# Other order of the first loads in a recommender tower, and xk of its first layer selected by TensorE

**Profile.** How to read it: one execution, slowest core, us unless ns; L and a number is a source line. 1 busy time by engine, 2 the same in 40 slices (tenths; PEclk the granted TensorE clock), 3 DMA queues, 4 the chain that set the end, 5 groups by cost and what they waited for, 6 DMA issues and landing times. The chain is left out here.

```text
span 687.1 us, 9217 instructions
## 1 busy us (share of the span) xinstructions
PE 604.1 (88%) x3394; PEld 221.1 (32%) x3394; DVE 580.8 (85%) x541; ACT 353.0 (51%) x550; POOL 502.2 (73%) x360
## 2 busy tenths in 40 slices
PE   3113687899999997999999999999999999989998
PEld 3001542232223422343224322432243224423344
DVE  7000926899999998999999999999999999979993
ACT  0000026555557546666566656754675467636861
POOL 6773004396898889888888898889888987566770
PEclk9999979999999999999999999999999999999999
DMA  5120399979923996299729981899089926992000
GB/s 126 21 22 3 67 222 234 223 135 242 244 46 36 240 225 167 28 217 213 210 23 201 214 230 14 179 230 235 13 169 228 215 55 135 238 210 70 1 2 1
DMA packets 89039, 95.95 MB, mean 140 GB/s; under 512 B 59829, under 2 KB 67794, under 8 KB 88994
## 3 DMA queue, kind: packets, MB, share of 16 engines
q1 hardware_dynamic: 78594, 91.23, 60.6%
q0 software_dynamic: 7552, 1.95, 3.0%
q10 hardware_dynamic: 2848, 2.18, 1.1%
HBM read 91.92 MB, written 3.94 MB: 140 GB/s over the span
## 5 line engine op out<-in xcount | busy, mean ns | idle before, releaser
L934 DVE TENSOR_TENSOR z<-xk,x0rep 128x1024 f32<-128x1024 f32 x460 | 526.3, 1216 | 39.0 <-ACT xk L733 15.1
L650 PE MATMUL acc<-z,w_sb 128*64 128x512 f32 x1840 | 438.4, 601 | 20.0 <-DVE z L934 17.6
L482 POOL TENSOR_TENSOR z_pool<-x0rep,xk_copy 128x1024 f32<-128x1024 f32 x116 | 275.6, 2378 | 106.5 <-DMA x0rep<-x_rows 54.4
L429 POOL DMA_INDIRECT emb<-tbl,idx x236 | 225.8, 957 | 62.0 <-issue 56.2
L650 PEld LDWEIGHTS acc<-z,w_sb 128*64 128x64 f32 x1840 | 125.9, 137 | 299.2 <-issue 173.2
L761 ACT ACTIVATE xk<-xk_copy 32x1024 f32<-32x1024 f32 x128 | 130.4, 1019 | 96.1 <-DVE z L934 90.3
L650 PE MATMUL acc<-z_pool,w_sb 128*64 128x512 f32 x464 | 119.6, 593 | 0.3 <-POOL z_pool L482 0.3
L772 ACT ACTIVATE xk_copy<-acc 64x512 f32<-64x512 f32 x128 | 75.2, 588 | 2.4 <-PE acc L650 1.2
L892 DVE TENSOR_TENSOR x0rep<-xk,line_of 125x1280 f32<-125x1280 f32 (+1 forms) x20 | 26.1, 1373 | 52.1 <-PE xk L577 52.1
L595 PE MATMUL acc<-x0rep 125*32 125x128 f32 (+1 forms) x368 | 23.9, 330 | 51.2 <-issue 51.2
L754 ACT ACTIVATE xk<-lay 128x1024 f32<-128x1024 f32 x16 | 16.4, 1028 | 81.5 <-DVE z L934 29.1
(11 more groups left out here) (54 smaller groups left out, 127.2 us busy)
## 6 DMA issues: line engine op xcount, KB each, us to landing
x0rep<-x_rows SPq DMA_DIRECT2D x128, 512.0 KB
lay<-x_rows SPq DMA_DIRECT2D x32, 512.0 KB
emb<-tbl,idx POOLq DMA_INDIRECT x236
squares<-x_rows SPq DMA_DIRECT2D x16, 128.0 KB
x_rows<-emb SPq DMA_DIRECT2D x7, 256.0 KB
x_rows<-emb SPq DMA_DIRECT2D x9, 128.0 KB
w_wrap<-w ACTq DMA_DIRECT2D x4, 128.0 KB, 2.9
w_sb<-w ACTq DMA_DIRECT2D x8, 64.0 KB
```

The costliest lines, as they stand in the source:

```text
L429: pool.indirect_dma_start(out=emb[:, i % 2, m, :], out_offset=None, in_=tables[m], in_offset=bass.IndirectOffsetOnAxis(ap=idx[:, i, m:m + ...
L482: pool.tensor_mul(z_pool[:, (count - 1) % POOL_RING, :], x0rep[:, g % X0_GROUPS, slot, :], xk_copy[:, side, :]).then_inc(z_pool_ready, 1)
L650: mm = pe.matmul(bank[c * H:(c + 1) * H, :], w[:, tile, :], src[:, c * COLS:(c + 1) * COLS], start=(k == 0), stop=last)
L934: dve.tensor_mul(z[:, (count - 1) % RING, :], xk[:, bank, :], src).then_inc(z_ready, 1)
```

**Old kernel.**

- median of 3 runs: 685.71 us (682.89 to 689.28)
- the profiled execution's own time: 689.01 us, span 687.1 us
- PE busy: 604.1 us (88%)
- DVE busy: 580.8 us (85%)
- ACT busy: 353.0 us (51%)
- POOL busy: 502.2 us (73%)
- moved by DMA: 95.95 MB, mean 140 GB/s

**Task.**

```python
e = stack([tbl_m[ids[:, m]] for m in range(32)], axis=1)      # (1024, 32, 16)
x0 = xk = e
for W in (W0, W1, W2):                                         # (32, h, 64)
    xk = relu(einsum('bmd,bhd,mhk->bkd', x0, xk, W))
    outs.append(sum(xk, axis=2))
z = concatenate(outs, axis=1)                                  # (1024, 192)
h = relu(concatenate([z, dense_ctx], 1) @ W_top1 + b_top1)
y = relu(h @ W_top2 + b_top2) @ W_top3
```

**Modification.** Side A of the first tile no longer loads the two layouts `lay`. It loads 48 rows of `x0_rows` once into `squares`, and TensorE makes both layouts in `xk` by eight matmuls with a 0/1 matrix `select` (made by two iotas on GpSimd and one compare on VectorE); ScalarE squares the first 32 rows afterwards. The four rounds of `keep_busy` ahead of the first product are gone. The gathers of the first tile come in three groups, and its rows are saved in four transfers, not five. Of the 16 loads of W0, nine stay where they were on SyncE's queue, two follow the first saves, and five go to ScalarE's queue behind `take_picked(0)`. The loads of W1's wrapped part come two rounds later, and those of W2 are split: two pairs and two pairs around the last rounds, the wrapped part in phase 0. The squares of side Bs are loaded after slot 3 of side A. In later tiles the second layout is loaded right behind the first, and the loads of Bs go ahead of the small transfers of the top network.

```diff
@@ constants
-FIRST_GATHERS = [[m for m in GATHERED[0] if m < X_ROWS - M], [m for m in GATHERED[0] if m >= X_ROWS - M]]
-
-FIRST_SAVES = 5
+
+LAST_ROWS = 21
+FIRST_GATHERS = [[m for m in GATHERED[0] if m < X_ROWS - M], [m for m in GATHERED[0] if m >= LAST_ROWS],
+                 [m for m in GATHERED[0] if X_ROWS - M <= m < LAST_ROWS]]
+FIRST_SAVES = 4
+
+W0_LOADS = (9, 2)
+SELECTED = ((0, 0, A),)
...
@@ SyncE
-            for t in range(TILES0):
-                for q in range(P // M):
...
+            load_w0(sp, 0, W0_LOADS[0])
...
-                sp.dma_start(squares[0:M, side, :],
-                             bass.AP(x0_rows, columns(i, side), [[PITCH, M], [1, WIDE]])).then_inc(rows_in[side], 16)
+                rows = X_ROWS if (i, 0, side) in SELECTED else M
+                sp.dma_start(squares[0:rows, side, :],
+                             bass.AP(x0_rows, columns(i, side), [[PITCH, rows], [1, WIDE]])).then_inc(rows_in[side], 16)
...
+                selected = (i, 0, side) in SELECTED
+                if i > 0 or (selected and side == A):
+                    load_rows(i, side)
+                if not selected:
+                    load_lay(i, side, 0)
                 if i > 0:
-                    load_rows(i, side)
-                load_lay(i, side, 0)
+                    load_lay(i, side, 1)
                 for slot in range(SLOTS):
...
                     load_x0(i, side, slot)
-                    if slot == 1:
+                    if slot == 1 and i == 0 and not selected:
                         load_lay(i, side, 1)
-                    if slot == 2 and i == 0:
-                        load_rows(i, side)
+                    if slot == 3 and (i, side) == (0, A):
+                        load_rows(0, Bs)
...
             sp.wait_ge(gathered_first[0], 16 * len(FIRST_GATHERS[0]))
-            save_x0(0, 0, 16, 0, saved_first)
+            save_x0(0, 0, X_ROWS - M, 0, saved_first)
             save_x0(0, 0, X_ROWS - M, M, saved_first)
-            sp.wait_ge(picked_out, 2)
-            save_x0(0, 21, 28, 21, saved_first)
-            sp.wait_ge(picked_out, 3)
+            load_w0(sp, W0_LOADS[0], sum(W0_LOADS))
             sp.wait_ge(gathered_first[1], 16 * len(FIRST_GATHERS[1]))
-            save_x0(0, 16, 21, 16, saved_first)
-            save_x0(0, 28, 32, 28, saved_first)
+            sp.wait_ge(picked_out, len([j for j, _ in PICKS if j == 0]))
+            save_x0(0, LAST_ROWS, M, LAST_ROWS, saved_first)
+            sp.wait_ge(gathered_first[2], 16 * len(FIRST_GATHERS[2]))
+            save_x0(0, X_ROWS - M, LAST_ROWS, X_ROWS - M, saved_first)
             sp.wait_ge(saved_first, 16 * FIRST_SAVES)
             load_side(0, A)
...
                 load_side(i, A)
+                load_side(i, Bs)
                 if i > 1:
...
-                load_side(i, Bs)
@@ TensorE
+            def select_rows(n, layout):
+
+                i, _, side = PHASES[n]
+                pe.wait_ge(rows_in[side], 16 * (i + 1))
+                for c in range(BLOCKS):
+                    for half in range(2):
+                        op = pe.matmul(xk[halves[half], layout, c * COLS:(c + 1) * COLS], select[:, layout, halves[half]],
+                                       squares[:, side, c * COLS:(c + 1) * COLS], start=True, stop=True)
+                op.then_inc(xk_ready[layout], 1)
+
             pe.wait_ge(w1_in, 16 * 12)
-            pe.wait_ge(gathered_first[-1], 16 * len(FIRST_GATHERS[-1]))
-            keep_busy(4, top)
+            pe.wait_ge(constants, 3)
+
+            pe.wait_ge(matched, 4 * len(PICKS))
+            for layout in range(len(E_SHIFT)):
+                select_rows(0, layout)
@@ ScalarE
             take_picked(0)
-            act.wait_ge(w1_wrap_in, 32)
-            load_w(w1_sb, w1_wrap, WRAP, w1_in, WRAPPED)
+            act.wait_ge(w0_twice_in, 32)
+            load_w0(act, sum(W0_LOADS), TILES0 * P // M)
             take_picked(1)
             make_wrap(w2_wrap, w2, w2_wrap_in)
             act.wait_ge(cleared, 1)
             act.dma_start(w0d_sb[0:M, :], w0d).then_inc(w0d_in, 16)
             take_picked(2)
-            load_w(w2_sb, w2.tensor, TILES, w2_in, STRAIGHT)
-            act.wait_ge(w2_wrap_in, 32)
-            load_w(w2_sb, w2_wrap, WRAP, w2_in, WRAPPED)
+            act.wait_ge(w1_wrap_in, 32)
+            load_w(w1_sb, w1_wrap, WRAP, w1_in, WRAPPED)
             take_picked(3)
-            act.dma_start(in3[H:K3, :], ctx_t[:, 0:P]).then_inc(ctx_in, 16)
+            load_w(w2_sb, w2.tensor, TILES, w2_in, STRAIGHT[:2])
             take_picked(4)
+            load_w(w2_sb, w2.tensor, TILES, w2_in, STRAIGHT[2:])
...
+            def square_selected(n):
+
+                for turn in range(TURNS):
+                    act.wait_ge(xk_ready[turn], n + 1)
+                i, _, side = PHASES[n]
+                square(i, side)
+
             def fill_first(n):
+                if PHASES[n] in SELECTED:
+                    return
...
                 fill_second(n)
+                if n == 0:
+                    act.wait_ge(w2_wrap_in, 32)
+                    load_w(w2_sb, w2_wrap, WRAP, w2_in, WRAPPED)
+                    act.dma_start(in3[H:K3, :], ctx_t[:, 0:P]).then_inc(ctx_in, 16)
```

More of the change, by code:

```diff
@@ L199, in build @@
         picked_sb = sb("picked_sb", [P, 2, P])
+        select = sb("select", [P, len(E_SHIFT), P])
         layer_out = sb("layer_out", [P, OUTS, COLS])
@@ L294, in build, with lays_before, load_w0 @@
         block = stack.enter_context(nc.Block())
+        def lays_before(i, side):
+            return sum((j, 0, side) not in SELECTED for j in range(i + 1))
         def copied_before(n):
             return sum(PHASES[m][1] < 2 for m in range(n + 1))
+        def load_w0(queue, lo, hi):
+            here_by = [0 * ROTATIONS[V], 0 * ROTATIONS[W], ROTATIONS[V], 0 * ROTATIONS[X]]
+            there_by = [ROTATIONS[V], ROTATIONS[W], ROTATIONS[W], ROTATIONS[X]]
+            for t, q in [divmod(n, P // M) for n in range(lo, hi)]:
+                shift = int(there_by[t][q] - here_by[t][q])
+                r = (shift - 1) // 2
+                first = 0 if shift % 2 == 0 else 1
+                start = int(first - here_by[t][q]) % M
+                rows = w0_twice[q].rearrange("n (r t k) -> (n r) t k", r=M, t=TILES0)[start:start + M, t, :]
+                tiles = w0_sb[r::PER_GROUP, 0:TILES0:TILES0 - 1, :] if shift % 2 == 0 else w0_sb[r::PER_GROUP, 1:3, :]
+                queue.dma_start(tiles, rows.rearrange("(g e) k -> g e k", e=2)).then_inc(w0_in, 16)
         def load_lines(queue, g):
@@ L318, in _ @@
             sp.wait_ge(w0_twice_in, 32)
-            here_by = [0 * ROTATIONS[V], 0 * ROTATIONS[W], ROTATIONS[V], 0 * ROTATIONS[X]]
-            there_by = [ROTATIONS[V], ROTATIONS[W], ROTATIONS[W], ROTATIONS[X]]
-            for t in range(TILES0):
-                for q in range(P // M):
[L323 to L329, removed]
+            load_w0(sp, 0, W0_LOADS[0])
             def save_x0(i, lo, hi, row, done):
@@ L375, in load_side @@
                     load_x0(i, side, slot)
-                    if slot == 1:
+                    if slot == 1 and i == 0 and not selected:
                         load_lay(i, side, 1)
-                    if slot == 2 and i == 0:
-                        load_rows(i, side)
+                    if slot == 3 and (i, side) == (0, A):
+                        load_rows(0, Bs)
+                    if slot == 3 and (i, side) == (0, A) and (0, 0, Bs) in SELECTED:
+                        load_rows(0, Bs)
             sp.wait_ge(gathered_first[0], 16 * len(FIRST_GATHERS[0]))
-            save_x0(0, 0, 16, 0, saved_first)
+            save_x0(0, 0, X_ROWS - M, 0, saved_first)
             save_x0(0, 0, X_ROWS - M, M, saved_first)
-            sp.wait_ge(picked_out, 2)
-            save_x0(0, 21, 28, 21, saved_first)
-            sp.wait_ge(picked_out, 3)
+            load_w0(sp, W0_LOADS[0], sum(W0_LOADS))
             sp.wait_ge(gathered_first[1], 16 * len(FIRST_GATHERS[1]))
-            save_x0(0, 16, 21, 16, saved_first)
-            save_x0(0, 28, 32, 28, saved_first)
+            sp.wait_ge(picked_out, len([j for j, _ in PICKS if j == 0]))
+            save_x0(0, LAST_ROWS, M, LAST_ROWS, saved_first)
+            sp.wait_ge(gathered_first[2], 16 * len(FIRST_GATHERS[2]))
+            save_x0(0, X_ROWS - M, LAST_ROWS, X_ROWS - M, saved_first)
             sp.wait_ge(saved_first, 16 * FIRST_SAVES)
@@ L440, in _ @@
                       allow_small_or_imprecise_dtypes=True).then_inc(counted, 1)
+            for n, first in enumerate(E_SHIFT):
+                pool.iota(select[:, n, :].rearrange("p (g e) -> p g e", e=PER_GROUP), [[2, GROUPS], [2, PER_GROUP]],
+                          base=first, channel_multiplier=-1, allow_small_or_imprecise_dtypes=True).then_inc(counted, 1)
             pool.wait_ge(idx_first_in, 16)
@@ L719, in square @@
                 act.activation(of_side, of_side, ACT.Square).then_inc(squares_ready, 1)
```

(19 more changed lines are left out.)

**After the run.** The kernel now needs 1.2% less time.

The changed kernel took 676.73 us, median of 10 runs (674.15 to 678.69), against 684.51 us before, median of 10. The ratio is 0.9879, with a 95% interval of 0.9852 to 0.9905: 8.3 us less. The profiled executions lie further apart, 674.71 us against 689.01 us: the one of before is near its kernel's slowest time (689.28 us) and the one of after near its fastest.

The account below looks back on a forecast made before the run. The prediction took the serial start as the bound, with TensorE and VectorE nearly full afterwards unless transfers at 219 GB/s fall behind. Phase 0 ending 8 us earlier, less 2.5 us given back, made 5.5 us: 680.0 us, range 675 to 685.5.

Parts of the forecast that it names:

- the likeliest outcome: Whole kernel: time within 1% of before, chance 0.56; faster by over 1% had 0.38, slower by over 1% 0.06.
- The picks end near 90, the first z comes near 93, phase 0 ends near 99: Start of the first tile: fewer W2 loads ahead of rounds 3 and 4 let phase 0 end 8 us earlier.
- Five W0 loads on ScalarE: Between picking rounds 0 and 1: 5.6 us at 1.12 us each, against some 2.6 before; side A's loads start near 84.6.
- The selection: Eight selecting matmuls ahead of the first product: 5.4 us at a clock of about 0.63; half of them free the first z.
- The wait for the third z goes: Phase 0: the 4.18 us wait for the third slot vanishes, as three slots and the rows have landed or nearly so.
- the 8 us: Start: the forecast gain at the end of phase 0, near 99 instead of 107.05, before anything is given back.
- 4.5 us less traffic pays, while transfers run near their limit: Side A's loads: two 0.52 MB layouts fewer, 0.07 MB of rows more, 4.5 us less traffic at 219 GB/s.
- Side Bs gives back 2 to 3 us: After phase 0: Bs needs its second layout and third slot some 8 us sooner, its transfers come only 3 to 4 sooner.
- forecast net of 5.5: Whole kernel: 8 us gained at the start less 2.5 us given back by side Bs, 5.5 us in sum.
- Later tiles change by less than 1 us: Tiles after the first: the new order of loads should change their time by less than 1 us.
- Both orders prefetch far ahead: Later tiles: loads come far ahead in the old and new order, the ground given for a change under 1 us.
- The slower case: Start: ScalarE's issuing delays every picking round, W2 loads compete with slots, the second layout holds later tiles up; about 689 us.

Follow-up runs that it names:

- the squares late: The changed kernel, with side Bs's squares loaded behind its own slot 2 and squared behind its second layout, as before; 675.09 us, ratio 0.9859.

**Why the time came out lower than forecast, within the range.**

The kernel lost 8.3 us (ratio 0.9879), where 5.5 us were forecast; the likeliest outcome was said to be within 1% (0.56), and faster by over 1% came (0.38). **The main cause of the measured outcome is that work starts sooner at two places. At the start, about 5 us: ScalarE no longer holds up the picks with its issues of W2, so that TensorE comes to the first product 7.6 us sooner in the traces, and side A of the first tile has 1 MB less in front of the slots of x0, so that these keep up. In the later tiles, about 3.3 us: the loads of side Bs no longer wait in SyncE's queue behind a small load that waits for an earlier result.** Undone one at a time in the changed kernel: with the 1 MB loaded again and read by nobody the ratio is 0.9944, which costs 0.0065 of 684.5 us or 4.4 us; with ScalarE's old order 0.9913, 2.3 us; with Bs behind the small load 0.9927, 3.3 us. The intervals are some 2 us wide to either side, and the three effects overlap (their sum is 10.0 us), so the sizes are rough. The new groups of gathers and saves were not undone alone; the loads of side A start at the same time with them (82.3 against 82.6 us), so no part of theirs is seen.

- **"The picks end near 90, the first z comes near 93, phase 0 ends near 99": right at its end, for errors that cancel.** The last pick was copied at 88.4 us, the first z came at 90.0 us, phase 0 ended at 99.44 us. Two terms were too long. Five W0 loads on ScalarE were put at 5.6 us; the trace has 3.17 us for them, and the loads of side A start at 82.26 us and not near 84.6. The selection was put at 5.4 us at a low clock; it took 3.65 us, at a granted clock of 1.00 from 90 to 100 us, where the kernel before had 0.63 in the same stretch. One was too short: from the first z to the end of phase 0 the forecast left 6 us, and it took 9.4 us.
- **"The wait for the third z goes": it was counted as gain, and it cost nothing.** The forecast took the 4.18 us that VectorE waited for the third slot as part of the 8 us. In phase 0 TensorE is the later one: it has work without a gap, since it runs its own busy matmuls between the products. From its first product to the end of the phase pass 7.94 us with waits of VectorE of 4.18 us (before), 1.63 us (after) and none (ScalarE's old order). The 7.6 us of phase 0 are 5.9 us of earlier picks and 1.75 us for the same number of matmuls (16 in the rows) at the full instead of the low clock, 3.65 us instead of 5.40.
- **"4.5 us less traffic pays, while transfers run near their limit": right, but only because the picks are early too.** In the kernel before, the traffic cost phase 0 nothing. Behind the early picks it does: with the two layouts loaded, whether used or not, the third z waits 4.6 to 5.1 us for its slot, TensorE stands still for 2.0 to 2.7 us ahead of the third product, and phase 0 ends at 105.3 to 106.0 us, against 99.4. The Trainium skill, "DMA: Bandwidth & Descriptors", section "Issuing engines are not separate DMA queues", says that transfers started by ScalarE, SyncE or GpSimd share the same 16 DMA engines and interleave, and that starting them from several engines saves issue time alone. The trace agrees: the 16 DMA engines are full (share 1.05, 243 GB/s) from 90 to 100 us, where ScalarE and SyncE both issue, and as full (1.04, 260 GB/s) from 100 to 110 us, where SyncE issues alone. And moving W2 loads out of ScalarE's way without sparing bytes gave ratio 1.0023.
- **That the picks and the transfers form two chains was not said, and it decides.** The picks alone made faster (the kernel before with only its W2 loads moved): phase 0 ends 5.1 us sooner, and 4.5 of it are lost by phase 3; 0.55 us remain, since the third slot of side Bs still lands at 127.8 us (4.24 us of waiting). The traffic made smaller, with ScalarE's old order in the changed kernel: no z of phase 0 waits for a slot, and the first z starts at 94.6 us because the picks end late. Only both together give a start near 90 us that the slots can follow.
- **"Side Bs gives back 2 to 3 us": not seen in the changed kernel's trace, seen in another.** From the end of phase 0 to phase 3 it gained another 1.6 us (25.2 us instead of 26.8). But the kernel with only the later loads of Bs put back has the same start, and its trace needed some 27.7 us for this stretch (estimated from its rows: VectorE is busy from 125.05 us on, and the two z in front of phase 3 take 2.36 us), 0.9 us more than before. It waited 3.77 us for a slot of Bs where the first waited 0.64 us, and reached the square product of tile 1 at 161.84 us and not 159.15. So the give-back exists in some executions. By ratios the start is worth 8.3 - 3.3 = 5.0 us, close to the forecast net of 5.5. The trace of before reached that square product at 168.39 us, 9.2 us later than the changed one; but it is of an execution 4.5 us slower than its kernel's median, so this pair overstates the start.
- **"Later tiles change by less than 1 us": this step failed.** "Both orders prefetch far ahead" was taken for granted and not read from the trace. Side Bs of tile 2 was issued at 238 us because SyncE stood at the load for the top network until 236.04 us: ScalarE took the earlier result only at 235.86 us. VectorE waited 3.11 us for x0 at 262 us and 3.08 us at 616 us. Issued from 221 us, it costs 0.6 us of waiting in all behind 200 us, not 7.4 us. With Bs alone put back the waits are 7.6 us, the stretch between the two square products goes from 446.0 to 449.6 us, and the ratio from 0.9879 to 0.9927, 3.3 us.
- **The slower case**, ScalarE's issues delaying every round and layouts holding later tiles up, near 689 us, did not happen: each of the picking rounds 2 to 4 came sooner than before (76.9, 82.0 and 87.3 us against 77.6, 87.4 and 92.9).

**What to carry to other kernels.**

Where a start has several chains that end together (here the picks and the transfers), shortening one can show a gain at the next mark and none at the end; follow it two phases further before it is counted. A wait of one engine is a cost only where the engine behind it stands still too: here VectorE's 4.18 us lay wholly in the shadow of TensorE's own work. Where the transfers are saturated, count the bytes that stand ahead of the first one needed, and replace loads that only rearrange data by an idle engine's work. In an in-order issuing queue, a small transfer that waits for a late result must not stand ahead of large loads that wait for nothing: list what each wait of the queue holds back.

**What the runs showed of the hardware that was not expected.**

The rate of saturated transfers differs between executions and kernels with much the same order. These are the stretches 90 to 110 us, at a DMA share of 1.04 or 1.05 (all 16 DMA engines busy), of the changed kernel and of the same kernel with only the later tiles' Bs loads moved (columns: PE, PEld, DVE, ACT, POOL, granted clock, DMA share, GB/s):

```profile
90.00:100.00 10.00, 9.40 (x44) 2.89 (x40) 4.81 (x4) 1.61 (x2) 0.00 (x0) 1.00 1.05 243
100.00:110.00 10.00, 6.84 (x24) 1.91 (x24) 7.85 (x7) 9.80 (x14) 3.82 (x2) 0.83 1.04 260
```

```profile
90.00:100.00 10.00, 9.64 (x46) 3.03 (x42) 4.80 (x4) 1.37 (x2) 0.00 (x0) 1.00 1.05 226
100.00:110.00 10.00, 6.60 (x22) 1.89 (x24) 7.61 (x7) 9.80 (x14) 2.38 (x1) 0.83 1.05 239
```

Their starts are the same code, and they moved 243 and 260 GB/s against 226 and 239. At the square product near 160 us the two lie 2.7 us apart, a third of the effect studied; that the rate is the reason is a reading, and why it differs stays open. The kernel with the squares late moved 278 and 280 GB/s in these stretches, the kernel before 219 and 230.

The granted clock does not follow from the order of ScalarE's issues alone. TensorE has two levels, 1.2 and 2.4 GHz. Before, it waited 5.13 us for ScalarE's copy in round 3, and its granted clock was then 0.50, the lower level, from 88 to 97 us, though it was busy for 8.62 of these 9 us. With the same order of issues and the selection in place of the busy rounds it waited 5.68 us, and the clock was 0.50 from 88 to 90 us and 1.00 from 91 us on, before the selection began at 92.61 us. Both kernels ran the same matmuls until then, so the selection cannot be the reason; why the clock rose some 6 us sooner stays open. In the kernel before, the sixteen matmuls ahead of the first product paid 1.75 us for it.
